# An output product moved three heads behind, and two residual terms moved from VectorE to ScalarE

## The chip, the cores and the metric

The kernel runs on all 8 cores of one Trainium2 chip. Each core works on its own slice and no core waits for another. The time is that of the device, in microseconds (us), of the slowest core; less is better.

## What is computed

The reference is one Macaron layer on `x` of shape (4, 256, 256):

```python
x = x + 0.5 * ffn(layernorm(x))      # a whole transformer block: softmax attention, then a mixture of experts
x = x + linear_attention(layernorm(x))
x = x + 0.5 * ffn(layernorm(x))      # the same block, same weights

def ffn(x):                          # 16 heads of 128, width 256
    h = rmsnorm(x, ln1_w)
    q, k, v = h @ wq, h @ wk, h @ wv
    ao = softmax(causal(q @ k.T / sqrt(128))) @ v @ wo      # summed over the heads
    x = x + ao
    t = rmsnorm(x, ln2_w)
    ... top 6 of 16 experts and one shared expert ...
    return x + (routed + shared)
```

With z the layer norm of X, the first half of the block gives Y = z + ao, and the layer's own residual needs X + 0.5 Y, to which half of the experts' output is added.

## The kernel before

**Work of a core.** Two cores share one batch element of 256 tokens, two tiles of 128. In the first block (L = 0) a core computes both tiles, in the second (L = 1) only its own. The stages are: a short start, attention L = 0 (from 12 to 92 us of the profile), the experts L = 0, the linear attention, attention L = 1 (from about 176 to 234 us) and the experts L = 1.

**Numbers in two parts.** Every matrix product is made of three passes over a high and a low part. So each result in PSUM is first copied by ScalarE (ACT) as the high part, and VectorE (DVE) then subtracts to get the low one: `qk_high`/`qk_low` (lines 503, 722), `v_high`/`v_low` (495, 711), `probsT_high`/`probsT_low` (521, 765), `context_high`/`context_low` (527, 772, 775). Weights come from HBM into `raw`, four slots, by SP; ACT rounds them to a high part (`round_weights`, line 482; some pieces are rounded by GpSimd, here POOL, line 419), and POOL subtracts to get the low part (`split`, line 424), in the order of the list `ORDER`. A DMA into a slot waits until POOL is done with the piece four places earlier.

**The attention loop.** TensorE (PE) takes for head j, in this order:

```python
for j in range(2, H):
    transpose_probs(j - 1)
    scores(j)
    if j + 1 < H:
        project_qk(j + 1)
    ...
    context(j - 1)
    if j + 1 < H:
        project_v(L, (j + 1) // 2, (j + 1) % 2)
        project_out(j - 2)
```

`project_out` multiplies a head's context by its slice of `wo` and adds it to `ao_bank`, one PSUM bank, over all heads. It is six matmuls in L = 0 and three in L = 1. DVE's order in head j is: mask and row minimum (`masked_scores`, line 740), `probsT_low(j - 1)`, `normalise(j)` (752, 757), `qk_low(j + 1)`, `context_low(j - 1)`, `v_low`. ACT's order is: `probsT_high(j - 1)`, `exponentials(j)` (512), `qk_high(j + 1)`, `context_high(j - 1)`, the first weight piece of the step, `v_high`, the other weight pieces of the step. Behind the last head PE fills its waits with dummy matmuls (`keep_warm`, line 1100).

**The pieces of a step.** `attention_steps` says which pieces each step needs: a query and key piece (`qk`) every step, a value piece (`wv`) every odd one, an output piece (`wo`) every even one; they are fetched and rounded about two steps ahead, into a ring of eight places. In L = 0, nine larger pieces for the experts (two of 128x704, seven of 128x768), rounded by POOL, are mixed in at steps 1, 3, 4, 6, 7, 9, 10, 12 and 14.

**The residual terms.** In heads 2 and 3 DVE makes z into Y (`residual`, line 689), for which the start has computed `scales` with seven short steps for both tiles (`rsqrt`, lines 364 to 379 as they run from 12.03 us). Behind the last head `rms_norm` adds `ao_bank` to Y (808). Among the experts, at i = 2, `half_residual` (821) makes X + 0.5 Y.

## Time and profile before

| what | us |
|---|---|
| median of 3 runs | 269.96 |
| lowest and highest | 269.29, 271.18 |
| the profiled execution | 270.64 |
| its span, on the slowest core (core 1) | 268.7 |
| spans of the eight cores | 264.9 to 268.7 |
| PE, DVE, POOL, ACT busy | 255.2, 198.8, 171.0, 158.5 |

The span runs from a core's first instruction to its last; 1.9 us of the profiled execution lie around it. Busy time of PE is modelled and is not PE at its peak.

### The profile page before, as it was taken

The page shows a single profiled execution, that of the slowest core. Times are in us where ns is not written, and L with a number is a line of the kernel's source. Part 1 is how long each engine was busy: PE and PEld are TensorE (multiplying, and loading weights), DVE is VectorE, ACT ScalarE, POOL GpSimd, SP SyncE. Part 2 cuts the span into 40 slices and gives each one's busy share as a digit, 9 for nine tenths or more (in the row PEclk, how much of TensorE's full clock was granted, in tenths as well). Part 3 has the DMA queues.
Part 4 walks back from the last instruction along what each step waited for, and adds up shares of the span by engine and source line. Part 5 has one row for each costly group of instructions (what it writes and reads, how often), then busy time and mean ns, then how long its engine had stood idle before and what let it go on. Part 6 is the DMA issues. An engine that isn't in the chain of part 4 may idle for free.

```text
span 268.7 us, 5605 instructions; the slowest of 8 cores (264.9 to 268.7 us)
## 1 busy us (share of the span) xinstructions
PE 255.2 (95%) x1865; PEld 233.2 (87%) x1865; DVE 198.8 (74%) x702; ACT 158.5 (59%) x405; POOL 171.0 (64%) x144
## 2 busy tenths in 40 slices
PE   8599899999998999999999998989999999999995
PEld 2398899999997699999999975578999999599995
DVE  4468787878787599547578988668888888578553
ACT  1558668687856377657446733136777776265551
POOL 1648798989975059988624835020999996067550
PEclk9799999999999999999999999999999999999999
DMA  6635866656583136666622450001454667125200
GB/s 134 201 87 131 189 130 156 194 161 188 158 215 118 59 80 160 193 164 180 168 78 78 94 147 0 2 2 37 115 154 143 177 154 196 49 63 172 61 0 20
DMA packets 16155, 32.29 MB, mean 120 GB/s; under 512 B 2048, under 2 KB 2816, under 8 KB 16128
## 3 DMA queue, kind: packets, MB, share of 16 engines
q1 hardware_dynamic: 15264, 31.40, 43.6%
q10 hardware_dynamic: 864, 0.54, 0.7%
q8 instruction: 15, 0.25, 0.4%
q14 instruction: 12, 0.10, 0.1%
HBM read 31.80 MB, written 0.13 MB: 119 GB/s over the span
## 4 chain that ended last, share of the span: by engine, by line
PE 47%; DVE 25%; ACT 9%; POOL 8%; DMA 7%; issue 3%; ACTq 0%; DVEq 0%
PE bank L1060 32%; ACT bank L512 5%; DMA raw<-att_dram 5%; POOL ring_l L424 4%; DVE QK L722 3%; PE bank L1100 3%; DVE work L757 3%; PE bank L1271 3%; DMA lnw<-ln_dram 3%; PE bank L1205 3%; DVE bank L740 2%; PE bank L1161 2%; DVE Vl L711 2%; ACT ring_h L482 2%; DVE Cl L775 2%
## 5 line engine op out<-in xcount | busy, mean ns | idle before, releaser
L424 POOL TENSOR_TENSOR ring_l<-raw,ring_h 128x512 fp32r<-128x512 f32 (+1 forms) x82 | 115.0, 1416 | 58.5 <-ACT ring_h L482 56.9
L482 ACT ACTIVATE ring_h<-raw 128x512 fp32r<-128x512 f32 (+1 forms) x67 | 45.2, 691 | 7.5 <-DMA raw<-att_dram 5.3
L1060 PE MATMUL bank<-ring_h,hT 128*128 128x256 f32 (+1 forms) x200 | 35.9, 301 | 0.0
L512 ACT ACTIVATE bank<-bank,nmax 128x256 f32<-128x256 f32 (+1 forms) x48 | 19.7, 410 | 22.3 <-DVE nmax L740 22.3
L831 DVE SCALAR_TENSOR_TENSOR work<-work,bank 128x192 f32<-128x192 f32 (+2 forms) x54 | 15.7, 333 | 20.8 <-ACT work L567 20.7
L424 POOL TENSOR_TENSOR kept_l<-raw,kept_h 128x768 fp32r<-128x768 f32 (+2 forms) x18 | 29.6, 1651 | 1.9 <-ACT kept_h L482 1.2
L1060 PEld LDWEIGHTS bank<-ring_h,hT 128*128 128x128 f32 x200 | 30.2, 189 | 0.0
L1060 PE MATMUL bank<-hT,ring_h 128*128 128x256 f32 x192 | 28.1, 282 | 0.0
L1060 PE MATMUL bank<-kept_h,hT 128*128 128x384 f32 (+2 forms) x144 | 28.0, 316 | 0.0
L1100 PE MATMUL bank<-zeros 128*128 128x512 bf16 x85 | 25.1, 427 | 1.2 <-DVE zeros L964 1.2
L1161 PE MATMUL bank<-QK 128*128 128x128 f32 (+1 forms) x144 | 24.9, 298 | 0.2 <-DVE QK L730 0.2
L1060 PEld LDWEIGHTS bank<-hT,ring_h 128*128 128x128 f32 x192 | 25.1, 190 | 0.0
L1060 PEld LDWEIGHTS bank<-kept_h,hT 128*128 128x128 f32 x144 | 23.4, 189 | 0.0
L1060 PE MATMUL bank<-ring_l,hT 128*128 128x256 f32 (+1 forms) x100 | 22.3, 304 | 0.9 <-DVE Vl L711 0.9
L722 DVE TENSOR_TENSOR QK<-bank,QK 128x512 fp32r<-128x512 f32 (+2 forms) x48 | 20.8, 460 | 2.8 <-ACT QK L503 2.8
L567 ACT ACTIVATE work<-bank,half_rstd 128x384 f32<-128x384 f32 (+2 forms) x27 | 14.9, 550 | 11.3 <-PE bank L1060 10.2
L757 DVE TENSOR_SCALAR work<-bank,rinv 128x256 f32<-128x256 f32 (+1 forms) x48 | 19.6, 437 | 1.1
L574 ACT ACTIVATE PT<-bank 128x384 fp32r<-128x384 f32 (+1 forms) x27 | 12.6, 467 | 12.9 <-PE bank L1271 12.9
L503 ACT ACTIVATE QK<-bank 128x512 fp32r<-128x512 f32 (+1 forms) x32 | 17.4, 545 | 4.6 <-PE bank L1060 4.5
L419 POOL TENSOR_SCALAR ring_h<-raw 128x512 fp32r<-128x512 f32 x15 | 9.3, 623 | 17.0 <-PE bank L1060 11.2
L1060 PE MATMUL bank<-hT,ring_l 128*128 128x256 f32 x96 | 19.6, 286 | 0.0
L740 DVE CUSTOM_DVE_ANT_0 bank<-bank,mask 128x256 f32<-128x256 f32 (+1 forms) x48 | 17.7, 396 | 2.6 <-PE bank L1161 2.4
(167 smaller groups left out, 622.3 us busy)
## 6 DMA issues: line engine op xcount, KB each, us to landing
raw<-att_dram SPq DMA_DIRECT2D x68, 256.0 KB, 3.2
raw<-gu_dram SPq DMA_DIRECT2D x18, 384.0 KB, 3.7
raw<-dn_dram SPq DMA_DIRECT2D x10, 384.0 KB, 4.1
raw<-gu_dram SPq DMA_DIRECT2D x4, 256.0 KB, 4.1
raw<-gu_dram SPq DMA_DIRECT2D x2, 352.0 KB, 3.4
raw<-dn_dram SPq DMA_DIRECT2D x2, 256.0 KB, 3.1
mask<-mask_dram ACTq DMA_DIRECT2D x1, 192.0 KB, 7.4
X<-x_dram ACTq DMA_DIRECT2D x1, 128.0 KB, 3.4
```

Of the source, the lines that this page charges most:

```text
L424: nc.gpsimd.tensor_tensor(lo, raw_place(n), hi.bitcast(F32), ALU.subtract)\
L482: nc.scalar.activation(place(piece)[0], raw_place(n), ACT.Copy).then_inc(act_rounded, 1)
L503: nc.scalar.activation(QKh[:, 512 * (g % 2):512 * (g % 2) + qkn], qk_bank(g)[:, 0:qkn], ACT.Copy).then_inc(qk_hi, 1)
L512: last = nc.scalar.activation(score_bank(g)[:, a:b], score_bank(g)[:, a:b], ACT.Exp, bias=nmax[:, q:q + 1], scale=-1.0, accum_out=rsum[:, ...
L567: nc.scalar.activation(tanh_t[u % 2][:, 0:width(u)], gate_bank(u), ACT.Tanh, scale=half_rstd[:, t:t + 1])\
L722: return v.tensor_tensor(QKl[:, a + o:a + o + n], qk_bank(g)[:, o:o + n], QKh[:, a + o:a + o + n].bitcast(F32), ALU.subtract)
L740: return v.tensor_tensor_reduce(out=score_bank(g)[:, a:b], in0=score_bank(g)[:, a:b], in1=added[:, a:b], scale=-SCALE, scalar=3.0e38, op0= ...
L757: last = v.tensor_scalar(probs[g % 2][:, a:b], score_bank(g)[:, a:b], rinv[:, q:q + 1], None, ALU.mult)
L831: made = [wrote(v.scalar_tensor_tensor(tanh_t[u % 2][:, o], tanh_t[u % 2][:, o], 1.0, gate_bank(u)[:, o], ALU.add, ALU.mult)) for o in halves]
L1060: last = nc.tensor.matmul(o, a, b, start=start and n == 0, stop=stop and n == len(hi + lo) - 1, skip_group_check=not (start and stop))
L1100: nc.tensor.matmul(idle[:, :], zeros[:, 0:P], zeros[:, :], start=True, stop=True)
L1161: last = nc.tensor.matmul(score_bank(g)[:, a:a + keys], part(qk, P * m, P)[q], part(qk, qn, keys)[k], start=n == 0, stop=q == 1, skip_grou ...
```

## The change

PE's `project_out` runs three heads behind rather than two, so the context has three buffers of a head (`LAG`) rather than two, and one product more is left behind the last head, where three dummy matmuls become one. The output pieces of the weights move from even steps to the next odd ones. ACT makes both residual terms from X and per-row factors in heads 8 and 9: Y as before, and X(1 + s/2) - ms/2 in place of X, s being the layer norm's factor and m the mean. DVE makes the factors in heads 6 and 7 (`residual_scales`, three short instructions a tile) and, behind the last head, adds `ao_bank` to Y and half of it to X. `half_residual` is gone. The seven steps for `scales` leave the start of L = 0 for heads 2 to 5. PE's `logits`, which overwrite the bank of `ao_bank`, wait for the added term.

```diff
 def attention_steps():
-        if j % 2 == 0 and j >= 2:
-            step.append(("wo", j // 2 - 1))
+        if j % 2 == 1 and j >= 3:
+            step.append(("wo", (j - 3) // 2))
         steps.append(step)
+    steps[-1].append(("wo", PAIRS - 1))
...
+LAG = 3
+ROOT_STEPS = {2: range(0, 2), 3: range(2, 4), 4: range(4, 6), 5: range(6, 7)}
...
-        Ch, Cl = sb("Ch", 2 * S, F32R), sb("Cl", 2 * S, F32R)
+        Ch, Cl = sb("Ch", LAG * S, F32R), sb("Cl", LAG * S, F32R)
...
                     round_weights("att", L, j, slice(1, None))
+                    if j in (8, 9) and j - 8 in QUERY_TILES[L]:
+                        residual(L, j - 8)
+
+            def residual(L, t):
+
+                act.wait_ge(residual_scaled, TILES * L + QUERY_TILES[L].index(t) + 1)
+                nc.scalar.activation(cols(Y, t), cols(X, t), ACT.Identity, bias=y_shift[:, t:t + 1],
+                                     scale=scales[:, TILES + t:TILES + t + 1])
+                nc.scalar.activation(cols(X, t), cols(X, t), ACT.Identity, bias=x_shift[:, t:t + 1],
+                                     scale=x_scale[:, t:t + 1]).then_inc(residual_ready, 1)
...
-            def residual(t):
-
-                link(centred(Y, t, scales[:, TILES + t:TILES + t + 1]))
+            def residual_scales(t):
+
+                scale = scales[:, TILES + t:TILES + t + 1]
+                v.tensor_scalar(x_scale[:, t:t + 1], scale, 0.5, 1.0, ALU.mult, ALU.add)
+                v.tensor_scalar(y_shift[:, t:t + 1], mv3[:, t, 0:1], scale, -1.0, ALU.mult, ALU.mult)
+                v.tensor_scalar(x_shift[:, t:t + 1], mv3[:, t, 0:1], scale, -0.5, ALU.mult, ALU.mult)\
+                    .then_inc(residual_scaled, 1)
...
-                    if j in (2, 3) and j - 2 in QUERY_TILES[L]:
-                        residual(j - 2)
+                    if L == 0 and j in ROOT_STEPS:
+                        rsqrt(*(layer_norm(t) for t in range(TILES)), steps=ROOT_STEPS[j])
+                    if j in (6, 7) and j - 6 in QUERY_TILES[L]:
+                        residual_scales(j - 6)
 
             def rms_norm(L):
+                dve.wait_ge(residual_ready, TILES * L + len(tiles))
                 dve.wait_ge(wo_done, H * (L + 1))
                 for t in tiles:
                     v.tensor_tensor(cols(Y, t), cols(ao_bank, t), cols(Y, t), ALU.add).then_inc(y_ready, 1)
+                for t in tiles:
+                    v.scalar_tensor_tensor(cols(X, t), cols(ao_bank, t), 0.5, cols(X, t), ALU.mult, ALU.add)\
+                        .then_inc(residual_added, 1)
...
-            def half_residual(L):
-                for t in QUERY_TILES[L]:
-                    last = v.scalar_tensor_tensor(cols(X, t), cols(Y, t), 0.5, cols(X, t), ALU.mult, ALU.add)
-                link(last)
...
-            rsqrt(*(layer_norm(t) for t in range(TILES)))
...
-                        project_out(j - 2)
+                        project_out(H - 4)
                     context(j - 1)
                     if j + 1 < H:
                         project_v(L, (j + 1) // 2, (j + 1) % 2)
-                        project_out(j - 2)
-                keep_warm(2, bank[2])
+                    if LAG <= j < H - 1:
+                        project_out(j - LAG)
+                project_out(H - 3)
+                keep_warm(1, bank[2])
                 transpose_probs(H - 1)
                 project_out(H - 2)
-                keep_warm(1, bank[2])
                 context(H - 1)
                 keep_warm(3, bank[2])
                 project_out(H - 1)
 
             def logits(k, t):
+                pe.wait_ge(residual_added, TILES * L + len(QUERY_TILES[L]))
```

## Rows read from the trace of the kernel before

**Rows 1.** Busy times in windows: stretch, length, engines, clock, DMA share, GB/s.

```profile
12.00:92.00 80.00, 77.49 (x619) 73.49 (x618) 62.48 (x211) 54.63 (x157) 62.24 (x51) 1.00 0.58 152
...
172.00:234.00 62.00, 59.65 (x464) 54.76 (x462) 51.44 (x196) 37.22 (x109) 38.70 (x37) 1.00 0.40 111
```

**Rows 2.** Timeline of PE, L = 0: start, length; `transpose_probs` opens each head.

```profile
22.88 0.49 PE L1172 MATMUL bank<-ident,work 128*128 128x128 f32 x3
...
27.35 0.49 PE L1172 MATMUL bank<-ident,work 128*128 128x128 f32 x3
...
33.14 0.49 PE L1172 MATMUL bank<-ident,work 128*128 128x128 f32 x3
...
42.21 0.49 PE L1172 MATMUL bank<-ident,work 128*128 128x128 f32 x3
...
47.09 0.49 PE L1172 MATMUL bank<-ident,work 128*128 128x128 f32 x3
...
87.23 0.55 PE L1172 MATMUL bank<-ident,work 128*128 128x128 f32 x3 [0.45 <-DVE work L757]
```

**Rows 3.** Timeline of PE, heads 2 and 3: an output product, a wait.

```profile
26.64 0.28 PE L1205 MATMUL bank<-ring_l,Ch 128*128 128x256 f32 x1
...
31.25 0.39 PE L1060 MATMUL bank<-PT,Vh 128*128 128x256 f32 x1 [0.85 <-DVE PT L765]
```

**Rows 4.** Timeline of DVE, L = 0, heads 2, 3 and 7.

```profile
28.79 0.42 DVE L711 TENSOR_TENSOR Vl<-bank,Vh 128x256 fp32r<-128x256 f32 x1 [0.71 <-ACT Vh L495]
29.13 0.88 DVE L689 TENSOR_SCALAR Y<-X,mv,scales 128x256 f32<-128x256 f32 x1
30.04 0.30 DVE L740 CUSTOM_DVE_ANT_0 bank<-bank,mask 128x128 f32<-128x128 f32 x1
...
48.31 0.30 DVE L740 CUSTOM_DVE_ANT_0 bank<-bank,mask 128x128 f32<-128x128 f32 x1 [0.39 <-PE bank L1161]
```

**Rows 5.** The tile Y: an instruction's shortest, median and longest time in ns.

```profile
L689 DVE TENSOR_SCALAR Y<-X,mv,scales x3: 403/589/880, 29.1 to 191.8; 128x256 f32<-128x256 f32 x3
```

**Rows 6.** Timeline of ACT, L = 0: weight roundings and what follows.

```profile
27.85 0.63 ACT L482 ACTIVATE ring_h<-raw 128x512 fp32r<-128x512 f32 x1 [1.24 <-DMA raw<-att_dram]
...
42.35 0.63 ACT L482 ACTIVATE ring_h<-raw 128x512 fp32r<-128x512 f32 x1 [0.94 <-DMA raw<-att_dram]
...
44.09 0.47 ACT L521 ACTIVATE PT<-bank 128x384 fp32r<-128x384 f32 x1
```

**Rows 7.** Waits of ACT from 12 to 92 us: total, times, longest.

```profile
ACT ring_h L482 <- DMA raw<-att_dram: 5.1, 7, 1.2
```

**Rows 8.** Timeline of DVE, attention L = 1: the masks of two heads that follow each other.

```profile
215.51 0.42 DVE L740 CUSTOM_DVE_ANT_0 bank<-bank,mask 128x256 f32<-128x256 f32 x1
...
218.80 0.42 DVE L740 CUSTOM_DVE_ANT_0 bank<-bank,mask 128x256 f32<-128x256 f32 x1
```

**Rows 9.** Timeline of DVE, the start: first of the seven steps, first `qk_low`.

```profile
12.03 0.21 DVE L364 TENSOR_SCALAR rv<-mv 128x1 f32<-128x1 f32 x2
...
14.94 0.69 DVE L722 TENSOR_TENSOR QK<-bank,QK 128x512 fp32r<-128x512 f32 x1 [0.97 <-ACT QK L503]
```

**Rows 10.** Timeline of POOL, L = 0: an experts' piece, then two attention pieces.

```profile
35.73 0.78 POOL L419 TENSOR_SCALAR kept_h<-raw 128x704 fp32r<-128x704 f32 x1
...
38.27 2.54 POOL L424 TENSOR_TENSOR ring_l<-raw,ring_h 128x512 fp32r<-128x512 f32 x2
```

**Rows 11.** Timeline, the start: ACT's form of the new residual work.

```profile
8.82 1.08 ACT L601 ACTIVATE Z<-X,shift,scales 128x256 f32<-128x256 f32 x2
```

**Rows 12.** Timeline, the experts L = 0: `half_residual`, and PE's next wait.

```profile
103.55 2.92 DVE L821 SCALAR_TENSOR_TENSOR X<-Y,X 128x256 f32<-128x256 f32 x2
...
108.50 0.52 PE L1271 MATMUL bank<-ident,work 128*128 128x128 f32 x3 [0.25 <-DVE PT L846]
```

**Rows 13.** Timeline of DVE behind the last head, L = 0.

```profile
91.36 0.76 DVE L808 TENSOR_TENSOR Y<-bank,Y 128x256 f32<-128x256 f32 x2 [0.60 <-PE bank L1205]
...
92.98 1.13 DVE L703 SCALAR_TENSOR_TENSOR hT<-bank,lnw,hT 128x128 fp32r<-128x128 f32 x4 [0.86 <-ACT hT L471]
```

More of the change, by code:

```diff
@@ L203, in program @@
         scales = sb("scales", 2 * TILES)
+        y_shift, x_scale, x_shift = (sb(n, TILES) for n in ("y_shift", "x_scale", "x_shift"))
         rv, ry, rt = (sb(n, 2 * TILES) for n in ("rv", "ry", "rt"))
@@ L280, in program @@
         centre_ready = sem("centre_ready")
+        residual_scaled, residual_ready, residual_added = (
+            sem("residual_scaled"), sem("residual_ready"), sem("residual_added"))
         past_stats, pool_step, z_past_ready = sem("past_stats"), sem("pool_step"), sem("z_past_ready")
@@ L526, in context_high @@
                     act.wait_ge(ctx_done, g + 1)
-                    nc.scalar.activation(Ch[:, S * (g % 2):S * (g % 2) + qn], ctx_bank[:, 0:qn], ACT.Copy)\
+                    nc.scalar.activation(Ch[:, S * (g % LAG):S * (g % LAG) + qn], ctx_bank[:, 0:qn], ACT.Copy)\
                         .then_inc(ctx_hi, 1)
@@ L769, in context_low @@
                     g = H * L + j
-                    a = S * (g % 2)
+                    a = S * (g % LAG)
                     dve.wait_ge(ctx_hi, g + 1)
@@ L884, in moe_added @@
                 last = max(i for i, (g, tt) in enumerate(UNITS[L]) if tt == t)
+                dve.wait_ge(residual_added, TILES * L + QUERY_TILES[L].index(t) + 1)
                 dve.wait_ge(down_done, unit(L, last) + 1)
@@ L1009, in _ @@
                         hidden_low(L, i - 1)
-                    if i == 2:
-                        half_residual(L)
                     if past == 2:
@@ L1205, in project_out @@
                         last = nc.tensor.matmul(cols(ao_bank, tiles[n]),
-                                                c[:, S * (g % 2) + P * n:S * (g % 2) + P * n + P], o,
+                                                c[:, S * (g % LAG) + P * n:S * (g % LAG) + P * n + P], o,
                                                 start=j == 0 and i == 0, stop=j == H - 1 and c is Cl,
@@ L1243, in logits @@
                 rest = wait_hT_high(k, t)
+                L = FFN_NORMS.index(k)
+                pe.wait_ge(residual_added, TILES * L + len(QUERY_TILES[L]))
                 product(logit_bank[:, E * t:E * t + E],
```

## The prediction

> **What bounds the kernel now.** I read the page's busy times first (they stand in the table above), then the windows by stage, then PE's timeline head by head, and then the timelines of DVE, ACT and POOL beside the heads that run long. In the two attention stages PE is idle for 2.5 of 80 us and for 2.35 of 62 us [rows 1]. So there is little idle time to win; work that leaves PE's path, or a wait that is added to it, is what counts. The reader should see three things.
>
> In L = 0 an undisturbed head lasts 4.47 us (22.88 to 27.35), but the next one lasts 5.79 and the one from 42.21 lasts 4.88 [rows 2]. The first long one is a wait of PE for `probsT_low` [rows 3]: DVE's mask of head 3 starts late, at 30.04, because `v_low` first waited for ACT and the residual then took 0.88 us [rows 4], the longest of the three there are [rows 5]; and ACT was late because a weight piece had not landed until 27.85 [rows 6]. The second one is the same with a piece that landed at 42.35, so that `probsT_high` began at 44.09 [rows 6], 1.88 us after the head opened, and PE lost 0.41 us (4.88 less 4.47). ACT waits for such pieces 7 times, 5.1 us in all [rows 7], and most of these waits are hidden.
>
> DVE is nearly as tight as PE. In a PE-bound head it waits for the scores a little, 0.39 us at 48.31 [rows 4]; that wait stands right behind a late head, and I take 0.2 us for a normal one as an estimate, so DVE's own round is about 4.27 us against 4.47.
>
> In L = 1 a head lasts 3.29 us (215.51 to 218.80) [rows 8] and DVE starts each mask without having waited for PE: there DVE's own round is the bound, and PE merely keeps up.
>
> **The output product leaves head 2.** In L = 0 one product is 27.35 - 26.64 = 0.71 us of PE [rows 2, 3]. Each later head still has one, and the one more behind the last head lies where PE waits for DVE anyway: at 87.23 PE had waited 0.45 us [rows 2] behind the two dummies that it replaces. So the move can save up to 0.71 us in L = 0, if PE stays the bound, and half of it, 0.36 us, in L = 1. I do not believe in it. Head 2 gets shorter, but head 3 waits for DVE, whose mask waits for a piece that lands at 27.85 as before; what PE gains in head 2 it waits for in head 3. In L = 1 DVE is the bound. I take 0, with -0.7 and -1.1 as the ends for one and for both stages.
>
> **DVE's work in the heads of L = 0.** Gone from heads 2 and 3 are two residuals, the first at 0.91 us (29.13 to 30.04) [rows 4], the second at 0.40 [rows 5]. The seven steps for both tiles ran from 12.03 to 13.97 us, 1.94 us for 14 instructions; at the start they cost nothing, as DVE then still waited 0.97 us for ACT before 14.94 [rows 9]. So taking them away there gains nothing, and they come back in heads 2 to 5 as about 0.4, 0.65, 0.6 and 0.35 us. Six factors come in heads 6 and 7; at the 0.14 us of these 14 instructions, or a little more, three of them are some 0.45 us a head. Head 3 opens 0.4 us earlier for it (0.4 of work in place of 0.91, and a little drain). From there on: 0.65 + 0.6 + 0.35 + 0.45 + 0.45 = 2.5 us, less the 0.4 of the second residual, less 0.2 us of DVE's spare time in each of five heads, is 1.1 us; the first 0.3 or so of lateness is hidden too, as PE wants the low part of the probabilities only about 0.3 us after it is there. Cost +0.8, with the 0.4 of head 3 deducted +0.4. Bounds: -0.5 (all hidden) and +1.5 (nothing hidden).
>
> **ACT and the weights in L = 0.** Three things come together. First, an odd step now has three attention pieces, an even one only one. ACT takes 0.63 us to round one [rows 6], of which 0.1 overlaps with the next instruction, so odd steps end 0.53 us later. Second, the ring of four raw slots: a piece's DMA starts when POOL is done four pieces before. POOL takes 1.27 us for an attention piece (2.54 for two) and 2.54 us with rounding for an experts' piece (35.73 to 38.27) [rows 10]; with three of the one and one of the other in an odd step it needs 3 x 1.27 + 2.54 = 6.35 us in a head of 4.47 us, and catches up in the even one. The wait that ended at 42.35 [rows 6] was for a piece whose slot POOL had left at 38.3 [rows 10], so 4.0 us from slot to use. With this, the second and third pieces of steps 5 and 11, whose slots are left only behind an experts' piece, land some 0.5 to 1.2 us too late each. Third, ACT's two residual passes in heads 8 and 9: by the row of the same form 0.54 us each [rows 11], 1.08 us a head; in head 9 they stand behind three roundings. Behind them in ACT's queue is `probsT_high`, for which DVE and then PE wait. A lateness of about 1.1 us is hidden, since ACT otherwise waits there for the mask; the head from 42.21 shows the price beyond it (1.88 us after the opening where 0.5 is normal: 1.4 late, 0.41 lost). Walking the pieces through with these numbers I get, against today's stalls, +0.1 to +0.3 at head 6, 0 to +0.5 at head 9, +0.3 to +0.6 at head 10 and +0.3 to +0.85 at head 12. Cost +1.5; bounds 0 (the pieces land 0.6 us sooner, as the median landing would have it) and +2.5.
>
> A page speaks against giving such work to ACT at all: the Trainium skill, "ScalarE: Activation LUTs", Rules for kernel authors, would leave adds and multiplications to VectorE, and budgets about 0.3 us and 0.83 ns an element for an activation, which as an estimate is 0.51 us for 256 elements. The row has 0.54. By the page's figure the sum would be 0.2 us lower over the four passes of L = 0, if all of them showed.
>
> **The experts' stage.** `half_residual` leaves: 2.92 us of DVE at 103.55 [rows 12] for two instructions on two SBUF operands, beside a POOL subtraction. PE waited for DVE once behind it, 0.25 us, at 108.50 [rows 12]. I take -0.3 (0 to -0.5), as PE has work meanwhile. In L = 1 the one such instruction lay in time that DVE then waited anyway: 0.
>
> **Behind the last head.** The new half sums read PSUM, like line 808 at 0.38 us each [rows 13]. Two of them end at about 92.12 + 0.76 = 92.9, and DVE waited for ACT until 92.98, 0.86 us [rows 13]: hidden, by 0.1 us. Without that cover they cost 0.76. `logits` come after gate and up and wait for nothing. I take 0 to +0.1.
>
> **L = 1.** The residual goes: 0.59 us on the bounding engine, the median of the three [rows 5]. The factors come in head 7: +0.45. Odd steps give POOL 3 roundings of low parts and two of high parts, so the even step's piece lands late, by some 0.5 us in one head, after which the pattern is in balance: +0.35 (0 to +1.2). Two ACT passes in head 9 are hidden, ACT having spare time there. Sum +0.2 (-0.6 to +1.1).
>
> **Sum.** 0 + 0.4 + 1.5 - 0.3 + 0.1 + 0.2 = +1.9 us. The profiled execution, 270.64 us with a span of 268.7, would become 272.5 with a span of 270.6. It lay 0.7 us above the median, so against 269.96 I forecast 271.9. A measurement can tell about 1%, 2.7 us, from no change, and this is less.
>
> **Rivals.** (a) *PE stays the bound and the change does what its parts can do.* The product out of head 2 is won, -0.7; the wait of head 3 without the residual, -0.5; -0.3 with the experts; L = 1 gains the residual and a part of the product, -0.8; the rest is hidden. Sum -2.3: 267.7, and 267.0 if DVE has more spare time than I see. For it: 97% PE busy in L = 0 [rows 1], and 0.39 us of spare time at 48.31 [rows 4]. Against it: DVE starts its masks in L = 1 without a wait. Chance 0.2.
> (b) *The raw slots become the bound: slower.* It decides from the point where `probsT_high` starts more than 1.6 us after its head opened, in heads 6, 9, 10 and 12 of L = 0. If pieces take 4.0 us from slot to use on the slowest core, each of these heads loses 0.5 to 1 us: +3 in place of +1.5; with DVE's +0.8 to +1.2 and +1 in L = 1 for the late even pieces the sum is about +4: 274.0. For it: the long heads of today are of this kind. Against it: most of the 7 waits are hidden. Chance 0.25.
> (c) *Both sides small.* The moves hide and the winnings hide as well: 270.0 within 1. Chance 0.2.
> The forecast itself, 271.9 within about 1, has 0.35.
>
> **Range and chances.** The range takes in the ends of the likeliest three: 268.3 to 274.0, which leaves out half of (a) and half of (b). Faster by over 1% (under 267.3) is a part of (a) alone: 0.08. Slower by over 1% (over 272.7) is nearly all of (b) and a fifth of the forecast: 0.32. Within 1%: 0.60.
>
> **What would show it.** In the changed kernel: head 3 of L = 0 still waits for DVE; masks in heads 4 to 8 start without DVE having waited for PE; ACT waits for raw pieces at the second or third rounding of steps 5 and 11, and the heads behind them last over 5 us; heads 9 and 10 are long by ACT's passes; in L = 1 heads stay at 3.29 us, head 3 loses its 0.4 us and the head after 7 gains as much; the wait of PE near 108 us is gone. I am wrong if heads 4 to 12 of L = 0 last 4.47 us throughout (then it is rival (a)), or if POOL idles long between odd and even steps.

## The result: slower by 1.1%, and the profile after

| what | before | after |
|---|---|---|
| median, us | 269.8 (6 runs) | 273.38 (6 runs, 272.46 to 274.25) |
| ratio, 95% interval | | 1.011 (1.0081 to 1.014) |
| the profiled execution | 270.64 | 272.56 |
| its span, slowest core | 268.7 (core 1) | 270.8 (core 5) |
| spans of the eight cores | 264.9 to 268.7 | 267.2 to 270.8 |

The two medians lie 3.6 us apart; the ratio, which comes with an interval, gives 3.0 us (2.2 to 3.8), and that is the figure used here. 1.9 us were forecast. In some executions the cores of one die, sometimes of both, are granted a lower clock and the time is some per cent longer; the medians below include these, the ratios and intervals don't. The profiled execution has 1.9 us more than that of before. The first reading is by stretches, over all eight cores, since each core now loses something else. Openings of heads are the rows of `transpose_probs`, as in [rows 2]; "behind" runs from the opening of head 15 to `rms_norm`'s first transposes of Y, and the experts' stretch from there to the start of the second block's attention, with the linear attention in it. All are means over the eight cores of one profiled execution, in us.

| kernel | L=0, heads 2 to 14 (lowest, highest core) | behind, L=0 | experts, linear att. | L=1, heads 2 to 14 | head 2 to the end |
|---|---|---|---|---|---|
| before | 59.80 (58.4, 60.5) | 8.55 | 82.92 | 43.55 | 245.48 |
| after | 61.86 (59.5, 64.6) | 8.62 | 82.82 | 43.67 | 247.79 |
| steps at the start | 62.60 (61.2, 63.5) | 8.62 | 82.11 | 43.61 | 247.71 |
| wo in even steps | 59.84 (59.4, 60.5) | 8.62 | 82.09 | 43.31 | 244.57 |
| three behind alone | 62.05 (61.1, 62.9) | 8.55 | 82.56 | 44.36 | 248.21 |
| five raw slots | 59.49 (59.5, 59.5) | 8.62 | 82.03 | 43.35 | 244.25 |
| before, five slots | 58.27 (58.3, 58.3) | 8.55 | 82.29 | 43.54 | 243.39 |
| three behind, wo even, five slots | 58.28 (58.3, 58.3) | 8.55 | 82.29 | 43.47 | 243.26 |
| all three mended | 58.10 (58.1, 58.1) | 8.62 | 81.93 | 43.30 | 242.62 |
| and factors early | 58.10 (58.1, 58.1) | 8.62 | 81.92 | 43.02 | 242.41 |
| and a pass a head | 57.78 (57.8, 57.8) | 8.62 | 81.97 | 42.91 | 242.12 |
| the same, four slots | 58.62 (57.9, 59.8) | 8.62 | 82.10 | 42.94 | 243.12 |

The change costs 2.3 us from the opening of head 2 to the end, and 2.06 of them lie in the heads of L = 0. By head, the mean over the cores (heads left out last 4.47 in all four, but for head 13 of the changed kernel, 4.51):

| kernel | 2 | 3 | 4 | 5 | 6 | 9 | 10 | 12 (longest) |
|---|---|---|---|---|---|---|---|---|
| before | 4.47 | 5.65 | 4.59 | 4.47 | 4.57 | 4.65 | 4.47 | 4.58 (5.32) |
| after | 3.99 | 5.55 | 4.90 | 4.90 | 4.61 | 4.77 | 4.88 | 5.87 (7.67) |
| five raw slots | 3.99 | 4.97 | 4.90 | 4.90 | 4.53 | 4.47 | 4.91 | 4.47 (4.48) |
| before, five slots | 4.47 | 4.50 | 4.60 | 4.47 | 4.47 | 4.47 | 4.47 | 4.47 (4.48) |

Now the rows of the changed kernel on core 5. The window of attention L = 0, answering to the first of [rows 1]; the columns are the same.

```profile
12.00:92.00 80.00, 76.47 (x611) 72.99 (x609) 60.91 (x212) 55.59 (x160) 61.40 (x51) 0.99 0.52 152
```

PE is idle for 3.5 of 80 us, 1.0 more than before. DVE and ACT are hardly busier than they were, so the loss isn't more work; it is PE waiting longer for the others. The timeline of PE (start, length, in brackets the idle time before and what ended it), against [rows 2, 3]:

```profile
26.28 0.55 PE L1190 MATMUL bank<-ident,work 128*128 128x128 f32 x3
...
30.23 0.39 PE L1078 MATMUL bank<-PT,Vh 128*128 128x256 f32 x1 [0.94 <-DVE PT L785]
...
32.11 0.49 PE L1190 MATMUL bank<-ident,work 128*128 128x128 f32 x3
...
55.36 0.49 PE L1190 MATMUL bank<-ident,work 128*128 128x128 f32 x3
...
60.29 0.49 PE L1190 MATMUL bank<-ident,work 128*128 128x128 f32 x3
...
65.14 0.49 PE L1190 MATMUL bank<-ident,work 128*128 128x128 f32 x3
...
69.61 0.49 PE L1190 MATMUL bank<-ident,work 128*128 128x128 f32 x3
...
73.31 0.39 PE L1078 MATMUL bank<-PT,Vl 128*128 128x256 f32 x1 [1.08 <-ACT PT L527]
...
75.78 0.49 PE L1190 MATMUL bank<-ident,work 128*128 128x128 f32 x3
```

Head 3 (26.28 to 32.11) still waits for DVE, head 9 (55.36 to 60.29) lasts 4.93, head 10 lasts 4.85, and head 12 (69.61 to 75.78) 6.17. The timeline of ACT says why, against [rows 6]:

```profile
27.32 0.63 ACT L488 ACTIVATE ring_h<-raw 128x512 fp32r<-128x512 f32 x1 [1.30 <-DMA raw<-att_dram]
...
57.27 0.47 ACT L527 ACTIVATE PT<-bank 128x384 fp32r<-128x384 f32 x1
...
60.11 1.15 ACT L488 ACTIVATE ring_h<-raw 128x512 fp32r<-128x512 f32 x2
61.16 0.59 ACT L565 ACTIVATE Y<-X,y_shift,scales 128x256 f32<-128x256 f32 x1
61.65 0.59 ACT L567 ACTIVATE X<-X,x_shift,x_scale 128x256 f32<-128x256 f32 x1
62.14 0.47 ACT L527 ACTIVATE PT<-bank 128x384 fp32r<-128x384 f32 x1
...
72.25 0.63 ACT L488 ACTIVATE ring_h<-raw 128x512 fp32r<-128x512 f32 x1 [2.12 <-DMA raw<-att_dram]
72.78 0.47 ACT L527 ACTIVATE PT<-bank 128x384 fp32r<-128x384 f32 x1
```

The number to read off is when `probsT_high` (L527) starts after its head opened: 57.27 - 55.36 = 1.91 us in head 9, 62.14 - 60.29 = 1.85 in head 10, 72.78 - 69.61 = 3.17 in head 12. These heads lost 0.46, 0.38 and 1.70 us over 4.47. Each loss is the lateness less 1.47 us, within 0.02; the head from 42.21 of before, 1.88 late and 0.41 lost [rows 2, 6], obeys the same rule. On the other cores of both kernels it holds in heads 6, 9, 10 and 12 within 0.06, with one exception (core 6, below). Heads 3 to 5, which wait for DVE, don't follow it. In head 10 no wait is to be seen: three roundings and two residual passes simply fill the time. In head 12 it is the third rounding of step 11, whose piece landed at 72.25. The timeline of POOL shows what that piece waited for, against [rows 10]:

```profile
66.49 1.29 POOL L430 TENSOR_TENSOR ring_l<-raw,ring_h 128x512 fp32r<-128x512 f32 x1
67.76 0.82 POOL L425 TENSOR_SCALAR kept_h<-raw 128x768 fp32r<-128x768 f32 x1
68.67 1.85 POOL L430 TENSOR_TENSOR kept_l<-raw,kept_h 128x768 fp32r<-128x768 f32 x1
70.47 3.75 POOL L430 TENSOR_TENSOR ring_l<-raw,ring_h 128x512 fp32r<-128x512 f32 x3
75.53 1.28 POOL L430 TENSOR_TENSOR ring_l<-raw,ring_h 128x512 fp32r<-128x512 f32 x1 [1.31 <-ACT ring_h L488]
```

The piece is the third of the three from 70.47; four pieces before it stands the one from 66.49, done at 67.78. SP issued its transfer at once:

```profile
67.81 0.33 SPq L411 DMA_DIRECT2D raw<-att_dram  x1
```

From slot to use it took 4.5 us, nearly all of it the transfer, where the median transfer of such a piece took 2.7 us. POOL worked without a pause from 60.02 to 74.22, so its work sets when the slot comes back; over two heads it has time to spare, 1.31 us before 75.53. The piece is late by a late slot and a long transfer together.

Core 6 has the longest head of all, 12 again: `probsT_high` starts 3.48 us after the opening, PE waits 1.40 us, and then the granted clock falls to half. PE's timeline, and the window behind it:

```profile
72.06 0.39 PE L1078 MATMUL bank<-PT,Vl 128*128 128x256 f32 x1 [1.40 <-ACT PT L527]
```

```profile
73.00:76.00 3.00, 3.00 (x17) 3.00 (x16) 2.40 (x7) 1.59 (x4) 1.61 (x2) 0.50 0.90 179
```

By the rule this lateness costs 2.01 us. The head lost 3.20 and the next one 0.35: about 1.5 us more, which go with the clock of 0.50, the lower level of 1.2 GHz. A wait as long need not bring this: in the first experiment PE of core 2 waited 1.52 us in head 12, and the head lost what the rule says. The waits of ACT for raw pieces from 12 to 92 us, in total, times and longest, on core 5 (against [rows 7]):

```profile
ACT ring_h L488 <- DMA raw<-att_dram: 4.2, 3, 2.1
```

Less in total than the 5.1 us of before, and yet a slower kernel: seven waits of up to 1.2 us were mostly hidden, one of 2.1 isn't. The timeline of DVE ahead of the masks of heads 5 and 6, the mask of head 7, and DVE behind the last head, against [rows 4, 13]:

```profile
38.08 0.33 DVE L382 TENSOR_SCALAR ry<-rt,ry 128x1 f32<-128x1 f32 x2
38.32 0.46 DVE L376 TENSOR_SCALAR rt<-rv,ry 128x1 f32<-128x1 f32 x2
38.81 0.30 DVE L760 CUSTOM_DVE_ANT_0 bank<-bank,mask 128x128 f32<-128x128 f32 x1
...
42.98 0.33 DVE L385 TENSOR_SCALAR scales<-rt,ry 128x1 f32<-128x1 f32 x2
43.34 0.30 DVE L760 CUSTOM_DVE_ANT_0 bank<-bank,mask 128x128 f32<-128x128 f32 x1
...
47.81 0.29 DVE L760 CUSTOM_DVE_ANT_0 bank<-bank,mask 128x128 f32<-128x128 f32 x1
...
92.87 0.76 DVE L831 TENSOR_TENSOR Y<-bank,Y 128x256 f32<-128x256 f32 x2 [0.66 <-PE bank L1223]
93.54 0.75 DVE L833 SCALAR_TENSOR_TENSOR X<-bank,X 128x256 f32<-128x256 f32 x2
94.48 1.13 DVE L723 SCALAR_TENSOR_TENSOR hT<-bank,lnw,hT 128x128 fp32r<-128x128 f32 x4 [0.20 <-ACT hT L477]
```

The masks start with no wait for PE, as in L = 1 of before [rows 8]: the short steps stand between one head's `v_low` and the next one's mask, 0.73 us of them ahead of head 5's, and DVE, not PE, sets the lengths of heads 4 and 5. The masks of heads 7 and 8 (47.81 and 52.27) start without a wait too, behind three factors each, and these heads last 4.47: the missing wait alone doesn't tell that a head is longer. Behind the last head the two half sums end at 94.29, before 94.48: hidden, with 0.2 us to spare.

### The profile page after: what moved, and what is told of

The parts are those of the page before. It is cut to its first block, busy times and chain, and to the rows that moved or that the text cites. A ratio compares the mean times of both kernels' runs of the same rounds, so it can differ in the third digit from the quotient of the medians.

```text
span 270.8 us, 5616 instructions; the slowest of 8 cores (267.2 to 270.8 us)
## 1 busy us (share of the span) xinstructions
PE 256.1 (95%) x1861; PEld 233.7 (86%) x1861; DVE 196.1 (72%) x708; ACT 160.9 (59%) x411; POOL 170.2 (63%) x144
## 4 chain that ended last, share of the span: by engine, by line
PE 36%; DVE 27%; ACT 12%; POOL 12%; DMA 9%; issue 3%; ACTq 0%; DVEq 0%
PE bank L1078 23%; POOL ring_l L430 6%; ACT bank L518 5%; DMA raw<-att_dram 4%; DVE QK L742 4%; POOL kept_l L430 4%; DVE work L777 3%; DVE bank L760 3%; PE bank L1118 3%; DMA lnw<-ln_dram 2%; DVE Vl L731 2%; DMA raw<-gu_dram 2%; ACT ring_h L488 2%; PE bank L1292 2%; DVE Cl L795 2%
## 5 line engine op out<-in xcount | busy, mean ns | idle before, releaser
L430 POOL TENSOR_TENSOR ring_l<-raw,ring_h 128x512 fp32r<-128x512 f32 (+1 forms) x82 | 114.4, 1411 | 60.5 <-ACT ring_h L488 59.0
L488 ACT ACTIVATE ring_h<-raw 128x512 fp32r<-128x512 f32 (+1 forms) x67 | 44.5, 690 | 5.9 <-DMA raw<-att_dram 4.2
L1118 PE MATMUL bank<-zeros 128*128 128x512 bf16 x81 | 24.0, 432 | 1.2 <-DVE zeros L985 1.2
L1179 PEld LDWEIGHTS bank<-QK 128*128 128x128 f32 x144 | 19.2, 190 | 0.8 <-DVE QK L750 0.6
```

Source lines behind the costliest of these rows:

```text
L430: nc.gpsimd.tensor_tensor(lo, raw_place(n), hi.bitcast(F32), ALU.subtract)\
L488: nc.scalar.activation(place(piece)[0], raw_place(n), ACT.Copy).then_inc(act_rounded, 1)
L1118: nc.tensor.matmul(idle[:, :], zeros[:, 0:P], zeros[:, :], start=True, stop=True)
L1179: last = nc.tensor.matmul(score_bank(g)[:, a:a + keys], part(qk, P * m, P)[q], part(qk, qn, keys)[k], start=n == 0, stop=q == 1, skip_grou ...
```

## The experiments

### The reciprocal root's steps back at the start

```diff
-                    if L == 0 and j in ROOT_STEPS:
-                        rsqrt(*(layer_norm(t) for t in range(TILES)), steps=ROOT_STEPS[j])
...
+            rsqrt(*(layer_norm(t) for t in range(TILES)))
```

> The changed kernel, with the seven steps for the layer norm's factor back at the start. If heads 4 and 5 of L = 0 are long (4.90 and 4.91 us) because these steps fill VectorE, they fall to 4.47 to 4.6 on all cores, head 3 gets no longer (its extra of 0.4 us leaves as well), and the kernel is 0.8 to 1.2 us faster than the changed one. If these heads are long by the wait for weight pieces instead, they stay at 4.9 and nothing is gained.

Measured: 273.33 us, ratio 1.0072 (1.0032 to 1.0111). Heads 4 and 5 fell from 4.90 to 4.47 us on every core, as the steps' price says. The time did not follow: head 6 went from 4.61 to 5.78 us in the mean (up to 7.33), head 9 from 4.77 to 5.04, head 12 from 5.87 to 6.19. What DVE gave back, PE spent waiting for raw pieces: in head 6 `probsT_high` starts 2.0 to 3.9 us after the opening, at most 1.84 in the changed kernel, and the rule gives the losses on seven of the cores. On core 1 (7.33 us) the granted clock fell to 0.50 behind a wait of PE of 1.81 us. That the pieces land no sooner when the heads ahead get shorter is how I read this. The gain of 0.8 to 1.2 us that I had expected did not come: the steps' cost is shown, and so is that it can't be won alone. Whether the kernel is 0 or 0.4% faster than the changed one, the intervals don't tell.

### Output pieces back in even steps

```diff
-        if j % 2 == 1 and j >= 3:
-            step.append(("wo", (j - 3) // 2))
+        if j % 2 == 0 and j >= 2:
+            step.append(("wo", j // 2 - 1))
         steps.append(step)
-    steps[-1].append(("wo", PAIRS - 1))
```

> The changed kernel, with the output pieces of the weights fetched and rounded in even steps, as before, though used one head later. If the third piece of an odd step is what makes head 12 long (4.5 to 7.7 us over the cores) and helps to make head 9 long, head 12 falls to 4.47 on nearly all cores, head 10 to under 4.7, and the kernel gains 1 to 2 us. If the long heads come from ScalarE's residual passes alone, heads 9 and 10 keep 4.8 to 4.9 and head 12 does not follow the schedule. A new wait can come up, as the output piece's place in the ring is free only a head later: 0 to 0.3 us in even steps.

Measured: 270.66 us, ratio 0.9992 (0.9967 to 1.0017). Heads 10 and 12 last 4.47 us on every core, L = 0 is back at 59.84, L = 1 falls to 43.31. Head 9 got longer, 5.12 us in the mean: the waits were spread otherwise, not all gone. One edit of the schedule takes back the whole loss, more than the 1 to 2 us expected of it.

### The product three heads behind alone

The kernel before with `LAG = 3`, the later product and wo in odd steps; everything else (residual terms, root, factors) as before.

```diff
-        if j % 2 == 0 and j >= 2:
-            step.append(("wo", j // 2 - 1))
+        if j % 2 == 1 and j >= 3:
+            step.append(("wo", (j - 3) // 2))
...
+                    if LAG <= j < H - 1:
+                        project_out(j - LAG)
+                project_out(H - 3)
```

> The kernel before, with only the product three heads behind and its pieces in odd steps; VectorE keeps the residual and the half residual. If PE's saved product of 0.71 us counts, L = 0 gets that much shorter where no other stall comes up. My theory: head 2 is 4.0 us and head 3 takes it back; heads 9 and 12 show the weight stalls of the changed kernel, so it is 0 to +1.5 us against the kernel before. If the stalls of heads 9 and 12 need ScalarE's residual passes, they are gone here and it is 0.5 to 1 us faster than before.

Measured: 274.5 us, ratio 1.0111 (1.0061 to 1.0161): as slow as the whole change, and a larger loss than I had expected of it. Heads 3, 6 and 12 last 6.24, 5.44 and 5.69 us in the mean, and L = 1 has one head (13) of up to 4.43. With the run before it this tells that the schedule of the pieces is enough to make the kernel slower, without ACT's passes or DVE's steps. Not all of it is late pieces, though: head 3 lasts 6.8 to 7.6 us on cores 1, 2 and 7, where the residual that this kernel still has on DVE took 1.38 to 1.45 us beside a POOL subtraction (the last section has the rows), and on cores 1 and 2 the granted clock then fell to 0.50 to 0.65.

### Five raw slots

```diff
-RING, RAW = 8, 4
+RING, RAW = 8, 5
```

> The changed kernel with five raw slots rather than four; nothing else. A DMA then starts when the piece five places earlier is done. If the slots hold up ScalarE at its third rounding, head 12 falls to 4.47 to 4.9 and head 9 to under 4.7 on all cores, worth 1 to 2 us on the slow ones, while heads 4 and 5 stay at 4.9 (VectorE) and head 10 at about 4.85 (three roundings and two residual passes). If the pieces are late by the DMA's own rate, nothing changes.

Measured: 269.07 us, ratio 0.9942 (0.9916 to 0.9968), a larger gain than the 1 to 2 us expected. In L = 0 every core has the same head lengths within 0.02 us, and head 12 lasts 4.47. ACT's timeline in step 11, where the changed kernel waited 2.12 us for the third piece:

```profile
68.83 1.18 ACT L488 ACTIVATE ring_h<-raw 128x512 fp32r<-128x512 f32 x2
69.87 0.52 ACT L527 ACTIVATE PT<-bank 128x384 fp32r<-128x384 f32 x1
```

The transfers into `raw` got no shorter: from 60 to 75 us they took up to 5.6 us from issue to landing, against 4.7 in the changed kernel. They are issued a piece earlier, and that is enough, so the DMA engines' rate is not the bound. What is left over 4.47 us is now the fixed price of the other parts: heads 3 to 6 of DVE's steps (in head 3 with PE's later product), head 10 of ACT's three roundings and two passes.

### The kernel before with five slots, and with the later product

The first changes one number of the kernel before; the second adds `LAG = 3` to it and leaves wo in even steps. Together they price the move of the product with no late piece in the way.

```diff
-RING, RAW = 8, 4
+RING, RAW = 8, 5
```

> The kernel before, with five raw slots rather than four. Its heads 6 and 9 (up to 4.91 and 5.21 us on the slow cores) and the odd one at 12 (5.32 us on one core) were put down to the raw slots: they should all be 4.47, worth 0 to 1 us on the slow cores, 0.2 to 0.4% in the time. Heads 3 and 4 (residual) stay near 5.7 and 4.6. If the raw slots had held up only the changed kernel, nothing changes here.

> As the run before it in this list, with only the product three heads behind (its pieces still in even steps), so that no wait for weights covers what the move is worth. Theory of the prediction: head 2 falls to 4.0 us and head 3 gives it back, 0 in all. Rival: PE is the bound and the saved 0.5 us of head 2 stays, L = 0 is 0.4 to 0.6 us shorter from head 2 to head 14; in L = 1 VectorE is the bound and head 2 of it, 3.13 in place of 3.49 us, is partly given back in head 3 (3.55 in place of 3.29): 0.1 us.

Measured: 268.07 us, ratio 0.9949 (0.991 to 0.9988), and 268.32 us, ratio 0.9926 (0.9889 to 0.9963). The fifth slot alone takes head 3 from 5.65 to 4.50 us, though the residual still stands in it; I had expected head 3 to stay at 5.7. PE's timeline of the first kernel (the openings of heads 3 and 4), and then ACT's:

```profile
27.24 0.49 PE L1172 MATMUL bank<-ident,work 128*128 128x128 f32 x3
...
31.74 0.49 PE L1172 MATMUL bank<-ident,work 128*128 128x128 f32 x3
```

```profile
26.36 0.65 ACT L482 ACTIVATE ring_h<-raw 128x512 fp32r<-128x512 f32 x1
```

The rounding that waited until 27.85 [rows 6] starts at 26.36 with no wait. Something else left with it: the residual in front of head 3's mask now lasts 0.40 or 0.41 us on all eight cores. Before, it took 0.87 to 1.48 us on seven of them, and on the eighth, where it took 0.41, head 3 lasted 4.76. So it seems that a late piece made head 3 long in two ways, by itself and by moving the residual beside a POOL subtraction. The later product makes head 2 shorter by 0.48 us (4.47 to 3.99) and head 3 longer by 0.48 (4.50 to 4.98): the stretch of 13 heads is 58.27 and 58.28. In L = 0 the move is worth nothing while DVE has the residual in head 3, in L = 1 0.07 us.

### All three mended

The changed kernel with five slots, wo in even steps and the root's steps at the start, the three edits shown above.

> The changed kernel with three of its costs taken out together: five raw slots, output pieces in even steps, the seven steps at the start. If the four causes I name are all there are, heads 4, 5, 9, 10 and 12 of L = 0 are all 4.47 and the stretch from head 2 to head 14 is 59.49 less 0.85 less 0.44 = 58.2 us; against the kernel before it gains 2 to 3 us in the time, 0.8 to 1.2%. If ScalarE's residual passes cost by themselves, heads 9 and 10 are still over 4.6.

Measured: 268.14 us, ratio 0.995 (0.9934 to 0.9966). The heads of L = 0 take 58.10 us, near the length expected, but the gain is 0.5% for the 0.8 to 1.2% expected, no more than the intervals allow for the kernel before with the slot alone, and head 9 lasts 4.78 us, which I had not foreseen. Heads 2 and 3 last 3.99 and 4.62: with neither residual nor steps in head 3, 0.33 us of the later product is kept. The opening of head 9 in PE's timeline, and ACT's timeline:

```profile
54.55 0.49 PE L1188 MATMUL bank<-ident,work 128*128 128x128 f32 x3
```

```profile
54.80 0.63 ACT L487 ACTIVATE ring_h<-raw 128x512 fp32r<-128x512 f32 x1 [0.27 <-PE bank L1221]
55.34 0.59 ACT L564 ACTIVATE Y<-X,y_shift,scales 128x256 f32<-128x256 f32 x1
55.84 0.59 ACT L566 ACTIVATE X<-X,x_shift,x_scale 128x256 f32<-128x256 f32 x1
56.33 0.47 ACT L526 ACTIVATE PT<-bank 128x384 fp32r<-128x384 f32 x1
```

The rounding of wo waits for its place in the ring, which a product three heads behind reads later (the matmuls of L1221), and two passes stand behind it: 56.33 - 54.55 = 1.78 us after the head opened. By the rule above that costs 0.31; it cost 0.31. What the change gains in the experts' stage can be read by itself here. The transposes of one group of tokens and of the next, PE's timeline, with `half_residual` (the product three behind, five slots):

```profile
103.00 0.49 PE L1273 MATMUL bank<-ident,work 128*128 128x128 f32 x3
...
106.90 0.52 PE L1273 MATMUL bank<-ident,work 128*128 128x128 f32 x3 [0.26 <-DVE PT L847]
```

and without it (all three mended):

```profile
103.11 0.49 PE L1290 MATMUL bank<-ident,work 128*128 128x128 f32 x3
...
106.59 0.49 PE L1290 MATMUL bank<-ident,work 128*128 128x128 f32 x3
```

3.90 us against 3.48; over the stage 82.29 against 81.93.

### The factors before both head loops

On top of the version before.

```diff
-                    if j in (6, 7) and j - 6 in QUERY_TILES[L]:
-                        residual_scales(j - 6)
...
+            for t in range(TILES):
+                residual_scales(t)
...
+                    residual_scales(OWN)
```

> As the run before it in this list, and the row factors made ahead of both attention loops rather than in heads 6 and 7. In L = 1, where VectorE is the bound, heads 7 to 10 should fall from 3.49, 3.40, 3.40 to 3.29: 0.4 us less; in L = 0 nothing changes, as the factors are hidden there. If PE were the bound of L = 1, nothing changes there either. The three short steps ahead of the loop of L = 1 could delay its first heads by up to 0.3 us.

Measured: 267.96 us, ratio 0.9927 (0.9896 to 0.9959). L = 1 falls from 43.30 to 43.02 us, 0.28 in place of the 0.4 or so that three instructions had promised (heads 8 and 9 from 3.48 and 3.40 to 3.29, head 10 stays at 3.41, so it was not the factors that made it long); L = 0 doesn't move.

### One pass a head, and the same with four slots

The first again on top of the version before; the second takes its fifth slot away.

```diff
-                    if j in (8, 9) and j - 8 in QUERY_TILES[L]:
-                        residual(L, j - 8)
+                    if j in (8, 9, 10, 11) and (j - 8) // 2 in QUERY_TILES[L]:
+                        residual(L, (j - 8) // 2, j % 2)
```

> The mended kernel (five raw slots, wo rounded in even steps, the reciprocal root's steps before the head loop, the factors before both head loops) with ScalarE's four residual passes one to a head (heads 8 to 11), where it had two in head 8 and two in head 9. Theory: head 9 is 4.78 us long because the rounding of wo and two passes of 0.49 to 0.59 us meet in it; with one pass a head it falls to 4.47 us on all cores, and the heads 2 to 14 of the first layer take 57.8 us for 58.10; time about 267.6 us, ratio to before 0.99. Rival: the 0.3 us is the rounding's own wait for its PSUM bank; then head 9 stays at 4.7 to 4.8 us and nothing else moves. Second layer as with the factors early, 43.0 us.

> The same kernel with four raw slots in place of five. Theory, that the even placing of wo's pieces is enough in the middle heads but the start is not covered by four slots: head 3 goes back to 5.0 to 5.7 us, heads 5 to 14 stay at 4.47 us but for 0 to 0.5 us in head 9; heads 2 to 14 take 58.5 to 59.5 us, time about 268.5 to 269.5 us, ratio to before 0.995. Rival, that two wo pieces in four slots still collide with other loads: a second long head of 5.2 us or more on at least half the cores, first layer 60 us or more, and the ratio is 1.00.

Measured: 266.73 us, ratio 0.9873 (0.9826 to 0.9919), the lowest median of all, though its interval overlaps that of the run before it; and with four slots 269.27 us, ratio 0.9948 (0.9918 to 0.9978). With five slots head 9 is 4.47 us on all cores, heads 2 to 14 last 57.78 us, and L = 1 loses its 3.41, which was thus the price of two passes in one head. In the timeline of ACT one wait of 0.27 us for a ring place is still there, in front of one pass, and harmless, since `probsT_high` starts 1.29 us after its head opened at 62.56:

```profile
62.82 0.63 ACT L487 ACTIVATE ring_h<-raw 128x512 fp32r<-128x512 f32 x1 [0.27 <-PE bank L1224]
63.36 0.59 ACT L565 ACTIVATE Y<-X,y_shift,scales 128x256 f32<-128x256 f32 x1
63.85 0.47 ACT L526 ACTIVATE PT<-bank 128x384 fp32r<-128x384 f32 x1
```

With four slots heads 3, 9 and 12 are again of another length on each core (4.61 to 5.24, 4.47 to 5.47, 4.47 to 5.05). The two theories split there: the mean, 58.62 us, and the time are as the first said, but head 9 is longer than it allowed (5.41 and 5.47 us on two cores) and head 12 comes back on three, a collision of the rival's kind, smaller and rarer than the rival had it. The placing of wo removes most of the trouble, the fifth slot all of it.

## Why the prediction was right, and where its steps were not

The direction and the range held: 3.0 us (2.2 to 3.8) of loss against 1.9 forecast. The most likely class, within 1%, did not come; slower by over 1% had 0.32. The result lies between the forecast and rival (b), whose mechanism decided it. The terms were added as if each stood alone, and they don't: with DVE's steps gone, head 6 alone cost 1.2 us more. That the sum came out within 1.1 us owes something to luck.

- **The output product leaves head 2: 0.** Right, and in part for its reason. In the changed kernel PE waited 0.94 us in head 3 where it had waited 0.85. But the late piece is only part of it: in the pair with five slots nothing is late, and still head 2 gives 0.48 and head 3 takes 0.48, for DVE's residual. Where DVE had nothing extra in head 3, 0.33 us of the 0.71 on offer were kept.
- **DVE's work in L = 0: +0.4.** Right in kind and nearly in size. Heads 4 to 8 were to cost +0.8 and cost 0.78 (heads 4 to 6: 4.59 + 4.47 + 4.57 before, 4.90 + 4.90 + 4.61 after). I had put a part of it on the factors in heads 6 and 7; in L = 0 they cost nothing; the root's steps, ahead of the masks of heads 4 and 5, cost nearly all of it (0.04 of the 0.78 are head 6's, counted with ACT below as well). Head 3 was to gain 0.4; heads 2 and 3 together gained 0.58 beside the late piece, where a residual of 0.88 us [rows 4] left for 0.43 us of steps. With five slots the residual lasts 0.41 and the two kernels have 8.97 and 8.96 us for heads 2 and 3: no gain at all.
- **ACT and the weights: +1.5.** This is the term that was mis-sized. Head 9 +0.12 (0 to +0.5) and head 10 +0.41 (+0.3 to +0.6) came as given. Head 6 cost +0.04, under the +0.1 to +0.3 given, and did not last over 5 us as was to be seen: its pieces were late only once DVE's steps had left heads 4 and 5 (5.78 us in that run). Head 12 was given +0.3 to +0.85 and cost 1.29 in the mean, 1.70 on the core with the longest span, 3.2 on the worst. Two numbers behind it were off: from slot to use I took 4.0 us from one row, and the row of core 5 has 4.5; and the price had no term for the granted clock, which fell behind core 6's wait. The four heads together cost 1.86 us in place of 1.5. That five slots, or wo in even steps, take most of it away shows the cause. POOL's pauses between odd and even steps, which were to speak against me if long, are 1.41 us before 60.02 and 1.31 before 75.53, both waits for ACT's rounding.
- **Head 10 and ACT's passes.** Shown by the run with five slots: 4.91 us with no wait for a piece. The Trainium skill, "ScalarE: Activation LUTs", Rules for kernel authors, advises against adds and multiplications on ScalarE; here that holds where ACT has three roundings too, and fails elsewhere: spread one to a head, the four passes cost nothing in L = 0, and `half_residual` is gone from DVE for them. Its budget of 0.51 us, an estimate for 256 elements, compares with 0.49 us from one pass's start to the next. (Against the 0.54 us of the prediction's row it makes 0.12 us over four passes, not the 0.2 given there.)
- **The experts' stage: -0.3.** Right: -0.36 where nothing disturbs it. In the changed kernel itself the mean shows only -0.10; three of its cores take about 1 us more there than the others, as two did in the kernel before, and why was not looked into.
- **Behind the last head: 0 to +0.1.** Right: +0.07 in L = 0 and +0.05 in L = 1. The half sums are hidden, with 0.2 us to spare.
- **L = 1: +0.2.** Right, +0.12, and nearly by its parts: the residual -0.51 (heads 4 and 5, not head 3 as I had it), factors +0.3 (heads 8 and 9), late pieces +0.3 (heads 7 to 9, 13 and 14), the later product -0.11. ACT's two passes, which I had taken as hidden, cost +0.1 in head 10.
- **Rival (b).** It was to decide from 1.6 us after the opening; the heads say 1.47. It was to cost 0.5 to 1 us in each of four heads; over 0.5 us were lost in head 12 on six cores and in head 9 on one. Its terms as named add up to 4.5 us or more, not 4.
- **Rival (a).** Its reading of "97% of PE busy" as PE being the bound is refuted for head 3 by the pair with five slots, as long as the residual stands there. Freed of the raw slots, the change's parts do give something: from the kernel before with five slots to the last version 1.27 us (243.39 to 242.12), of it 0.49 in L = 0, 0.63 in L = 1 and 0.32 in the experts' stage.

Is part of the 3.0 us the slowest core's luck? Hardly. The spans of all cores are on record for each execution: over 6 of the changed kernel the mean core has 269.2 us and the slowest 271.5, over 23 of the kernel before, taken with the first experiments, 266.6 and 268.8. The mean core lost 2.6 us and the slowest 2.7. Nor did the core with the longest stretch of heads have the longest span: core 6 took 64.6 us for heads 2 to 14 and core 5 62.4, but core 5 opened head 2 at 22.29, core 6 at 20.41. What stays open: whether the steps' place alone changes the time of the changed kernel was not settled.

## What to carry to other kernels

Moving a load in a schedule is a change of its buffers' rotation: before moving it, write down for each piece the time from the slot's release to its use, compare it with the longest transfer on any core rather than the median, and try one buffer more, which here was one digit and worth 0.5% (0.1 to 0.9) before any other change. A sum of waits says little; take each wait's end against the time at which its consumer is wanted, since only what goes beyond that slack is paid. Terms that share a stage don't add: look for what a shorter stage brings out. Work put on an engine that is idle on average cost nothing here when it was spread one piece to a stage, and 0.3 to 0.4 us when two pieces met a stage's other burdens.

## What the runs showed of the hardware that was not expected

**Late input and the clock at the start made the longest spans.** In the last version with five slots the heads are alike on all cores, yet the spans are 262.3 to 264.8 us. Cores 0, 2 and 6, the longest, open head 2 at 22.5 to 22.7 us, the other five at 20.3 to 21.0; from there to the end all eight take 242.0 to 242.5. The windows from 8 to 12 us of core 0, then of core 1 (the column behind the engines is the granted clock, as a share of full speed):

```profile
8.00:10.00 2.00, 0.86 (x4) 0.71 (x5) 0.00 (x0) 1.35 (x4) 1.75 (x2) 0.70 1.02 261
10.00:12.00 2.00, 2.00 (x8) 0.88 (x5) 1.42 (x9) 2.00 (x6) 0.56 (x2) 0.50 0.90 304
```

```profile
8.00:10.00 2.00, 1.96 (x11) 1.18 (x12) 0.77 (x3) 1.90 (x6) 1.92 (x3) 1.00 0.96 308
10.00:12.00 2.00, 2.00 (x17) 1.81 (x16) 2.00 (x16) 1.00 (x3) 1.90 (x3) 1.00 0.55 133
```

On core 0 PE stood idle for 2.48 us behind its dummies until ACT's Z was there, 0.64 us on core 1. Then the granted clock fell to 0.50, the lower level of 1.2 GHz, and head 2 opened at 22.49 us in place of 20.34: 1.1 us for the later Z (9.14 against 8.04) and 1.05 in which the clock was lower. Cores 2 and 6 show the same. A long wait alone did not do it: PE of cores 3 and 7 stood idle there for 2.20 and 2.72 us, their Z came at 8.54 and 8.72, and their clock stayed at 1.00. In the profiled execution of every kernel of this study at least one core has a mean granted clock of 0.994 or less, enough to hide differences of a microsecond between kernels.

**Vector instructions on two SBUF operands beside GpSimd.** In the kernel before with five slots, the instructions of `half_residual`; shortest, median and longest time in ns:

```profile
L821 DVE SCALAR_TENSOR_TENSOR X<-Y,X x3: 415/929/2064, 101.3 to 242.8; 128x256 f32<-128x256 f32 x3
```

The same instruction takes 0.42 or 2.06 us. In the kernel before, the two long ones [rows 12] lie beside three POOL subtractions in a row, 1.88 us each; their successors, with one operand in PSUM, take 0.38 us each (the row at 93.54), but POOL stands idle there, so this doesn't show that PSUM protects them. The Trainium skill, "SBUF — State Buffer", SBUF: two separate sides, says that a VectorE instruction with two SBUF inputs and a GpSimd instruction that reads SBUF exclude each other for a whole instruction; the 2.06 us agree with it. The residual, with a single tensor in SBUF, does likewise in the run of the later product alone, core 1:

```profile
26.84 1.28 POOL L426 TENSOR_TENSOR ring_l<-raw,ring_h 128x512 fp32r<-128x512 f32 x1
```

```profile
26.89 1.38 DVE L691 TENSOR_SCALAR Y<-X,mv,scales 128x256 f32<-128x256 f32 x1
```

At its shortest it takes 0.40 us; here it ended at 28.27, just behind the subtraction's end at 28.12.

**Cores draw different delays for the same transfers.** With four slots `probsT_high` of head 12 of the changed kernel started up to 3.48 us after the opening, and the head lasted from 4.47 to 7.67 us on the eight cores of one execution, some 1.2 us of the 7.67 being the lower clock; with five, 4.47 or 4.48 on all.
